# Front stage of a language-model tower: another order of VectorE's work, and the quotient by ScalarE's exp(-ln) with a Newton step

## What was changed

VectorE's `exponents(p + 1)` now comes right behind the division of pair p and ahead of `add_rows(p)`, no longer behind it; `norm_sums(p - 1)` comes between the numerator and the division. The last pair's place there is taken by the first mixture's layernorm of sequence 0. The reciprocal on VectorE is left out: ScalarE makes exp(-ln(d)) of the denominator d (`inverse`), and VectorE corrects it by one Newton step, three operations in `divided` where there were a reciprocal and a product. ScalarE's order follows: `inverse(p)` stands ahead of the reads of v and r of the next pair, and `exps(p + 1)` behind them. The bound EDGE on the exponent of the current token's term is 40 in place of 60.

```diff
@@ -171,7 +171,7 @@
 
 
 PAIRSEQ = B // 2
-EDGE = 60.0
+EDGE = 40.0
 BANKS_A = 4
 
 
...
@@ -316,10 +316,11 @@
             kit.apart(pool)
             gather(2)
             gather(3)
-            for n in range(4, 4 * PAIRSEQ, 2):
+            for n in range(4, 4 * PAIRSEQ - 2, 2):
                 roots(n)
             pool.wait_ge(y_var, 1)
             ln_rstd(kit, pool, moe.rstd, moe.var_eps).then_inc(y_rstd, 1)
+            roots(4 * PAIRSEQ - 2)
             pool.wait_ge(moe_in, 7 * 16)
             pool.wait_ge(y_norm, 1)
             y = moe.y[:, :, 0:C]
@@ -388,7 +389,7 @@
 
             def weighted_means(p):
                 dve.drain()
-                dve.wait_ge(exps_ready, 3 * p + 2)
+                dve.wait_ge(exps_ready, 5 * p + 2)
                 dve.wait_ge(w_read, place[("v", p, 2)] + 1)
                 dve.tensor_tensor(num[:, :, :], fresh[:, :, :], vT[:, p % 2], ALU.mult)
                 for i in range(3):
@@ -397,19 +398,27 @@
                 for i in range(3):
                     dve.tensor_tensor_scan(pnum[:, i, 1:T + 1], away[:, i, :], num[:, i, :], 0.0, ALU.mult, ALU.add)
                 dve.drain()
-                dve.wait_ge(exps_ready, 3 * p + 3)
+                dve.wait_ge(exps_ready, 5 * p + 3)
                 dve.tensor_tensor(num[:, :, :], now[:, :, :], vT[:, p % 2], ALU.mult)
                 dve.drain()
-                dve.tensor_tensor(now[:, :, :], now[:, :, :], qden[:, :, 0:T], ALU.add)
+                dve.tensor_tensor(now[:, :, :], now[:, :, :], qden[:, :, 0:T], ALU.add).then_inc(den_ready, 1)
                 dve.tensor_tensor(num[:, :, :], num[:, :, :], pnum[:, :, 0:T], ALU.add)
                 dve.drain()
                 dve.wait_ge(w_read, place[("r", p, 2)] + 1)
                 dve.tensor_tensor(num[:, :, :], num[:, :, :], gate[:, p % 2], ALU.mult)
-                dve.reciprocal(now[:, :, :], now[:, :, :])
+
+            def divided(p):
+
+                dve.wait_ge(exps_ready, 5 * p + 5)
+                dve.tensor_tensor(now[:, :, :], now[:, :, :], fresh[:, :, :], ALU.mult)
+                dve.drain()
+                dve.scalar_tensor_tensor(out=now[:, :, :], in0=now[:, :, :], scalar=2.0, in1=fresh[:, :, :],
+                                         op0=ALU.subtract, op1=ALU.mult)
                 dve.drain()
                 if p > 0:
                     dve.wait_ge(out_psum, 2 * p)
-                dve.tensor_tensor(z[:, :, :], num[:, :, :], now[:, :, :], ALU.mult).then_inc(z_ready, 1)
+                dve.scalar_tensor_tensor(out=z[:, :, :], in0=num[:, :, :], scalar=-1.0, in1=now[:, :, :],
+                                         op0=ALU.mult, op1=ALU.mult).then_inc(z_ready, 1)
 
             def add_rows(p):
                 for u in range(2):
@@ -453,8 +462,8 @@
 
             norm_rows(0)
             norm_rows(1)
+            exponents(0)
             for p in range(PAIRSEQ):
-                exponents(p)
                 if p + 2 < PAIRSEQ:
                     norm_rows(p + 2)
                 if p > 1:
@@ -462,13 +471,17 @@
                 weighted_means(p)
                 if p > 0:
                     norm_sums(p - 1)
+                divided(p)
+                if p + 1 < PAIRSEQ:
+                    exponents(p + 1)
+                else:
+                    ln_stats(dve, x1[:, 0:J, :], moe.stats, moe.mv, moe.var_eps, 1e-6).then_inc(y_var, 1)
+                    dve.wait_ge(y_rstd, 1)
+                    ln_apply(dve, moe.y[:, :, 0:C], x1[:, 0:J, :], moe.mv, moe.rstd).then_inc(y_norm, 1)
                 add_rows(p)
             norm_sums(PAIRSEQ - 1)
-            ln_stats(dve, x1[:, 0:J, :], moe.stats, moe.mv, moe.var_eps, 1e-6).then_inc(y_var, 1)
             read_logits(PAIRSEQ - 2)
             dve.memset(ones, 1.0)
-            dve.wait_ge(y_rstd, 1)
-            ln_apply(dve, moe.y[:, :, 0:C], x1[:, 0:J, :], moe.mv, moe.rstd).then_inc(y_norm, 1)
             read_logits(PAIRSEQ - 1)
 
             dve.drain()
@@ -662,6 +675,12 @@
                 act.wait_ge(gaps_ready, 3 * p + 3)
                 act.activation(now[:, :, :], now[:, :, :], ACT.Exp).then_inc(exps_ready, 1)
 
+            def inverse(p):
+                act.wait_ge(den_ready, p + 1)
+                act.activation(fresh[:, :, :], now[:, :, :], ACT.Ln).then_inc(exps_ready, 1)
+                act.wait_ge(exps_ready, 5 * p + 4)
+                act.activation(fresh[:, :, :], fresh[:, :, :], ACT.Exp, scale=-1.0).then_inc(exps_ready, 1)
+
             def routed(p):
                 for u in range(2):
                     if p > 0:
@@ -681,18 +700,17 @@
             gates(0)
             for p in range(PAIRSEQ):
                 if p + 1 < PAIRSEQ:
-                    keys(p + 1, 0)
-                    keys(p + 1, 1)
-                    if p > 0:
-                        exps(p)
-                    keys(p + 1, 2)
+                    for i in range(3):
+                        keys(p + 1, i)
                     if p + 2 < PAIRSEQ:
                         turned(p + 2)
+                    inverse(p)
                     for i in range(3):
                         values(p + 1, i)
                     gates(p + 1)
+                    exps(p + 1)
                 else:
-                    exps(p)
+                    inverse(p)
                 if p > 0:
                     routed(p - 1)
             routed(PAIRSEQ - 1)
```

More of the change, by code:

```diff
@@ L258, in embed_and_route @@
         (small_in, w_loaded, rows_ready, folded, zeroed, cleared, var_ready, rstd_ready, xn_ready, w_psum, w_read,
-         met, gaps_ready, exps_ready, z_ready, out_psum, h_done, x1_ready, logit_psum, logit_read) = kit.sems(
+         met, gaps_ready, exps_ready, z_ready, out_psum, h_done, x1_ready, den_ready, logit_psum, logit_read) = kit.sems(
             "a_small_in a_w_loaded a_rows_ready a_folded a_zeroed a_cleared a_var_ready a_rstd_ready a_xn_ready a_w_psum "
-            "a_w_read a_met a_gaps_ready a_exps_ready a_z_ready a_out_psum a_h_done a_x1_ready a_logit_psum "
+            "a_w_read a_met a_gaps_ready a_exps_ready a_z_ready a_out_psum a_h_done a_x1_ready a_den_ready a_logit_psum "
             "a_logit_read")
```

## What the kernel has to compute

```python
h = _L0_tok_ref(x, L0_tok_W)
h = h + _L0_attn_ref(_layernorm(h, axis=-1), ...)
h = h + _L0_ffn_ref(_layernorm(h, axis=-1), ...)   # router on that layernorm
...
def _L0_attn_ref(x, time_decay, time_first, ...):
    k, v, r = ...                     # three projections of x mixed with its shift by one token
    def step(carry, kv):
        p, q, o = carry
        kt, vt = kv
        no = jnp.maximum(o, u + kt)
        A = jnp.exp(o - no)
        Bc = jnp.exp(u + kt - no)
        y = (A * p + Bc * vt) / (A * q + Bc)          # the quotient
        no2 = jnp.maximum(w + o, kt)
        A2 = jnp.exp(w + o - no2)
        B2 = jnp.exp(kt - no2)
        return ((A2 * p + B2 * vt, A2 * q + B2, no2), y)
    return jnp.einsum('btc,oc->bto', sigmoid(r) * y, Wo)
```

## The kernel as it stood

| what | us |
|---|---|
| median of 3 executions | 2375.97 |
| the profiled execution's own time | 2375.98 |
| its span in the trace | 2374.2 |
| VectorE busy in the span | 1209.1 |
| ScalarE busy in the span | 775.0 |
| TensorE (matmul) busy in the span | 2081.6 |
| VectorE busy in 60 to 120 / 120 to 180 / 180 to 240 / 240 to 300 | 46.15 / 43.77 / 41.99 / 45.34 |
| TensorE busy in the same four | 52.34 / 55.02 / 46.28 / 31.33 |
| granted TensorE clock in the same four | 0.96 / 0.72 / 0.76 / 0.56 |

### Its profile

The page is one execution under the profiler, slowest core; times in us unless marked ns, Lnnn a source line. Parts: engine busy times, 40 slices in busy tenths (PEclk is TensorE's granted clock), DMA queues, the critical chain, the costliest instruction groups (busy, mean ns, idle before and its releaser), DMA issues. The chain is left out here.

```text
span 2374.2 us, 29716 instructions
## 1 busy us (share of the span) xinstructions
PE 2081.6 (88%) x10840; PEld 1304.1 (55%) x10848; DVE 1209.1 (51%) x2811; ACT 775.0 (33%) x1330; POOL 514.9 (22%) x718
## 2 busy tenths in 40 slices
PE   4887516899898899986999999879999999999997
PEld 2343313354454454444566666546555878787885
DVE  5776866655755765634766776535711222222221
ACT  2212101445445444544455555312111111111111
POOL 5100113231331322101111111110072222222222
PEclk9977556999999999997999999978999999999999
DMA  3600000000000000000000000020023122222221
GB/s 65 226 11 0 0 1 12 1 1 1 1 1 1 1 1 1 1 1 25 5 6 6 5 6 5 5 90 1 7 87 100 29 60 61 58 55 55 66 33 18
DMA packets 42131, 66.10 MB, mean 28 GB/s; under 512 B 10362, under 2 KB 34206, under 8 KB 39713
## 3 DMA queue, kind: packets, MB, share of 16 engines
q1 hardware_dynamic: 25858, 48.43, 6.3%
q0 software_dynamic: 16128, 15.76, 3.9%
HBM read 35.66 MB, written 30.03 MB: 28 GB/s over the span
## 5 line engine op out<-in xcount | busy, mean ns | idle before, releaser
L1288 ACT ACTIVATE e<-c_ps_s 128x512 f32<-128x512 f32 x384 | 220.6, 598 | 254.0 <-PE c_ps_s L1114 253.2
L928 DVE TENSOR_REDUCE row_max<-c_ps_m 128x1 f32<-128x512 f32 x384 | 255.4, 686 | 63.4 <-PE c_ps_m L1098 57.4
L2585 DVE TENSOR_TENSOR e_f<-e_ps_u,e_gate 128x512 f32<-128x512 f32 x120 | 83.0, 692 | 309.4 <-ACT e_gate L2828 309.4
L2828 ACT ACTIVATE e_gate<-e_ps_g 128x512 f32<-128x512 f32 x120 | 71.6, 597 | 441.2 <-PE e_ps_g L2755 441.2
L2386 POOL DMA_INDIRECT out<-m_o,m_row_of x80 | 125.6, 1570 | 304.8 <-issue 282.8
L1098 PE MATMUL c_ps_m<-c_kT,qT 96*128 96x512 bf16 x384 | 153.5, 400 | 27.2 <-DVE row_max L928 26.2
L1114 PE MATMUL c_ps_s<-qT,c_kT 97*128 97x512 bf16 x384 | 150.1, 393 | 25.5 <-DMA qT<-max_rows 15.1
L2769 PE MATMUL e_ps_o<-m_w,e_f 128*128 128x192 f32 x960 | 166.7, 331 | 1.4 <-DVE e_f L2585 1.4
L2769 PEld LDWEIGHTS e_ps_o<-m_w,e_f 128*128 128x128 f32 x960 | 154.9, 190 | 14.7 <-issue 12.9
L2759 PE MATMUL e_ps_u<-m_xT,m_w 64*128 64x256 f32 x480 | 135.3, 402 | 0.0
L2755 PE MATMUL e_ps_g<-m_xT,m_w 64*128 64x256 f32 x480 | 135.3, 402 | 0.0
(11 more groups left out here) (427 smaller groups left out, 4065.9 us busy)
## 6 DMA issues: line engine op xcount, KB each, us to landing
dealt<-x SPq DMA_DIRECT2D x8, 1290.0 KB, 13.4
m_x<-dealt SPq DMA_DIRECT2D x40, 258.0 KB, 2.7
m_w<-in_w13e SPq DMA_DIRECT2D x8, 1152.0 KB, 5.4
m_w<-in_w2e SPq DMA_DIRECT2D x8, 576.0 KB, 6.6
out<-h SPq DMA_DIRECT2D x8, 384.0 KB, 4.6
c_twice<-conv SPq DMA_DIRECT2D x16, 128.0 KB, 2.3
out<-m_o,m_row_of POOLq DMA_INDIRECT x80, 3.5
e_s<-in_s SPq DMA_DIRECT2D x1, 1152.0 KB, 6.2
```

What stands on the lines that cost most here:

```text
L928: dve.tensor_reduce(row_max[:, n // J, n % J:n % J + 1], ps_m[:, n % 2, :], AX_X, ALU.max)\
L1288: act.activation(e[:, n % LIVE_E, :], ps_s[:, n % 2, :], ACT.Exp, scale=QSCALE).then_inc(e_ready, 1)
```

## Measured

New time over old: 0.9845, so faster.

The changed kernel takes 2341.35 us, the median of 4 executions (2337.5 to 2342.6), beside 2377.18 us (4 executions, 2375.4 to 2380.2) for the kernel before: a ratio of 0.9845, 95% interval 0.9828 to 0.9862, or about 36 us less. The profiled execution has a span of 2340.9 us, 33.3 us under the 2374.2 us of the one before.

The account below looks back on a forecast made before the run. The prediction took VectorE to bound the front stage's pairs, with TensorE becoming the bound after the change. Gains of about 8, 15 and 13 us between pairs and 1 in the tail made 37 us: 2339 us, range 2324 to 2352.

Parts of the forecast that it names:

- The removed work: VectorE in the pairs: four reciprocals of 9.75 us go, two more operations per pair come, 25 us less work.
- The exponents under the output product: VectorE's 9.3 us of exponents move under the wait for the output product; the 15.69 us wait for ScalarE's exponentials goes.
- the inverse under the norm: norm_sums on VectorE (6.1 us) covers ScalarE's ln and exp, some 5.5 us a pair with two table loads.
- TensorE as the new bound: In the pairs, r holds the next output product: TensorE near 53 us a pair, VectorE needing only some 44.
- idle at two places only: VectorE in the front stage idles 31.7 us ahead of the additions to h and once 15.69 us for ScalarE's exponentials.
- The tail: End of the front stage, behind the last pair: shortened, a gain of about 1 us.
- The danger named: In every pair the inverse delays reads of v, TensorE idles ahead of r at half clock: 2385 us; slower got 0.02.

Follow-up runs that it names:

- the kernel kept busy: New order with VectorE's reciprocal, plus 13, 5 and 36 unread matmuls ahead of TensorE's wait for z in pairs 1 to 3, against the kernel before: 2358.53 us, ratio 0.9916.
- the first run with the filling: New order with VectorE's reciprocal, plus 26, 12 and 72 unread matmuls ahead of TensorE's wait for z in pairs 1 to 3, against the kernel before: 2399.22 us, ratio 1.0097.

## Afterwards

### Why the prediction was right, and where not

The measured 36 us have two sources, and runs with one part alone tell them apart. The main one is the work taken off VectorE, which bounds the pairs: with the inverse and the old order the kernel took 2356.3 us beside 2378.5 before, 22 us less; the rows have 25.0 us less work, and 0.84 us a pair of new waits for ScalarE. The other 15 us come from the new order on top of it (2341.35 us); in the traces, at the start of the bisection, the two shares are 21.7 and 11.4 us. The order alone was worth only 4 us (2374.3 beside 2378.5): with the long reciprocal TensorE stood idle for 12.7 us ahead of the output product of pair 1 and did it in 15 us at 1.2 GHz, and the tail lost 6.1 us. With that idle time filled by matmuls that nobody reads, the same order took 2358.5 us, beside 2377.7 before.

**The removed work.** The prediction took 25 us of work off VectorE, by the mean durations of the reciprocal and the product. That held: three operations of 1.76 us a pair, none slower for its two inputs and a scalar. But the sum gave pair 0 no share of it: z of pair 0 came 5.1 us earlier, which was not forecast, and from there to z of pair 1 it was 4.8 us and not the 8 forecast.

**The exponents under the output product, and the inverse under the norm.** The first held. The idle time ahead of the additions fell from 31.7 to 13.4 us, and the wait for ScalarE's exponentials, once 15.7 us, is gone. The inverse took 5.5 us of ScalarE as forecast, 4.3 where its first table load had run ahead, and VectorE waited for it only in pair 0, 0.85 us. The norm was hardly needed for that: the two products behind the denominator take 3.5 us, and in the kernel with the inverse and the old order, where no norm stands there, VectorE waited just 0.84 us a pair.

**TensorE as the new bound.** This step was half right. The prediction said that r of the next pair would hold the output product and let a pair take near 53 us, and that VectorE alone would need 44. The pairs took 47.6, 47.2 and 45.2 us from z to z, and VectorE's part of them without its waits was 44.7 us in the first, as forecast, but 38.7 us in the two others, which have no rows to norm for a later pair. The 53 us were read from a stretch in which the output product took 15 us: from z of pair 1 to the end of r of pair 3 it was 54.8 us before and 49.4 us after. r held the output products up by only 4.6, 0.9 and 2.2 us behind z. But TensorE now came to them straight from r, without a pause, and they took 8.3 us and not 15 in pairs 1 and 2. The bound did show when VectorE's waits for the logits, 14.5 us, were taken away by putting the copies behind the numerator and denominator: z of pair 3 came only 5.2 us earlier, and the kernel took 2333.1 us.

**The router's logits.** The step that was missing: the prediction has VectorE idle at two places only, but copies of the router's logits stand between the exponents and the numerator. They cost nothing there before, because the additions to h had come late. With the exponents moved ahead of the additions, VectorE came to them before TensorE had made them, and waited 8.5 and 6.0 us. From z of pair 1 to z of pair 2 the faster output product outweighed that, and the gain was 21.3 us, not 15; from there to z of pair 3 it was 7.9, not 13.

**The tail.** The term that failed. The prediction gave it 1 us of gain; it lost 6.0 (37.9 to 44.0 us from the last z to the bisection). GpSimd's five sums had moved beside the last norm of VectorE and stopped it for 5.6 us, of which 1.25 reached TensorE; with the sums put ahead of it the norm took 2.56 us again and the kernel 2333.9 us. The other 4.8 us are the logits of pairs 2 and 3 at 1.2 GHz throughout, 11.6 us a pair where it had been 9.2; TensorE was idle for 28 us ahead of the last output product in both kernels, and why its clock came back for a while before and not after is not shown.

**The sum.** By the marks of the traces the gains are 5.1 us at z of pair 0, then 4.8, 21.3 and 7.9 from z to z, and -6.0 in the tail: 33.1 us. The prediction had 8, 15, 13 and 1, 37 in all. The total met by luck: the clock gave more in the middle than the tail and the logits took.

**The ways it might have failed.** The danger named was that ScalarE's inverse would hold back the reads of v, leave TensorE idle ahead of r and put it at half clock, for 2385 us. The hold-up was there (3.2 us in pair 1; 11.5 us in pair 2 with the old order), and so was the half clock, for the first four matmuls behind it; its effect on the time was the reverse: it moved TensorE's pause from ahead of the output product, where VectorE waits, to ahead of r, where it cost less than the clock gave back.

### What to carry to other kernels

Count the work that a change takes from the bounding engine and the idle time that it takes as two sums: here the first held by itself, and the second hung on TensorE's clock. Where the bounding engine waits for a short burst of another, look at what that one did just ahead of it: with a pause there the burst took 15 us in place of 8.3, and here a late start of its earlier work was better than an early one. When a wait is taken out of an in-order engine, look at each instruction behind it that had been covered by it, above all small copies.

### What the runs showed of the hardware that I had not expected

- Matmuls whose result nothing reads can shorten a kernel: 54 of them, some 49 us of TensorE's time in what had been idle, took the kernel with the order alone from 2374.3 to 2358.5 us. The granted clock from 120 to 240 us rose from 0.72 to 0.93.
- The length of the pause just ahead does not tell the clock by itself. Behind 3.2 us in the changed kernel four matmuls took 3.75 us (1.88 at full clock); behind 3.2 us in the kernel with GpSimd's sums moved, 2.58 us; behind 2.6 us in the kernel with the inverse alone, 1.96 us; and behind 2.3 us, in pair 0 of the kernel kept busy, the output product fell to half on its way. The clock also fell where there was little of a pause (0.93 us): among the changed kernel's router products of pair 0, pairs of matmuls with an output of 64x4 went from 0.38 us (150.74 us) to 0.59 (151.48 us). What decides it, these runs don't show.
- A VectorE operation on 128x192 took 2664 ns in place of 375 beside a GpSimd sum of 2.62 us. How much of that shows hangs on TensorE: in the first run with the filling, where nearly all the logits of pair 2 were made at full clock, TensorE waited 5.66 us for the norm, where it waited 1.25 us in the changed kernel, and both had the same GpSimd order:

```profile
318.61 3.67 PE L600 MATMUL a_ps_w<-ident,x 128*128 128x128 f32 x16 [5.66 <-DVE x L129]
```
